# Graph layer with gathered messages: the residual prepared in the prologue, gather indices copied for four groups at once, another order of the last messages, the two edge paths exchanged

## The diff under test

x is loaded into z in three parts ahead of the h1 stores, and VectorE adds the bias in the prologue; GpSimd did that after the last gather. The indices of sixteen tiles (four groups) are copied at once into one of two buffers. In the last group VectorE's operations and its loads of window starts come in another order. The general path becomes the branch that is written first, and the path taken here the else branch, on ScalarE, TensorE and VectorE.

```diff
@@ -134,7 +134,7 @@
         a1 = sb("a1", [P, 2, KF * GE])
         e2 = sb("e2", [P, 2, TILES * F])
         msg = sb("msg", [P, 4, TILES * F])
-        idx_now = sb("idx_now", [P, 4, TILES], I32)
+        idx_now = sb("idx_now", [P, 2, UNROLL * TILES], I32)
         sel = sb("sel", [P, 2, TILES, WIN])
         agg = sb("agg", [P, KF, NP + WIN])
 
@@ -161,7 +161,8 @@
         o_loaded = sem("o_loaded")
         XT_CUTS = [0, 512, 1024, 2048, NP]
         xT_loaded = [sem(f"xT_loaded{i}") for i in range(4)]
-        x_loaded = sem("x_loaded")
+        X_CUTS = [0, 8, 12, NTILES]
+        x_loaded = [sem(f"x_loaded{i}") for i in range(3)]
         att_loaded = [sem(f"att_loaded{i}") for i in range(2)]
 
         consts_ready = sem("consts_ready")
@@ -268,6 +269,10 @@
             for c in range(2):
                 sp.dma_start(att[:, c, :], attrT[:, c * 2 * HE:(c + 1) * 2 * HE]).then_inc(att_loaded[c], 16)
             sp.dma_start(m2_sb[:, :, :], m2_W.rearrange("(k p) f -> p k f", p=P)).then_inc(m2_loaded, 16)
+            x_v = x.rearrange("(t p) f -> p t f", p=P)
+            for i in range(3):
+                a, b = X_CUTS[i], X_CUTS[i + 1]
+                sp.dma_start(z[:, a:b, :], x_v[:, a:b, :]).then_inc(x_loaded[i], 16)
 
             for u in range(UNITS):
                 n = min(2, NTILES - 2 * u)
@@ -284,7 +289,6 @@
                 for k in range(2):
                     attributes(q, k)
 
-            sp.dma_start(z[:, :, :], x.rearrange("(t p) f -> p t f", p=P)).then_inc(x_loaded, 16)
             sp.dma_start(o1_sb[:, :, :], o1_W.rearrange("(k p) f -> p k f", p=P)).then_inc(o_loaded, 16)
             sp.dma_start(o2_sb[:, :, :], o2_W.rearrange("(k p) f -> p k f", p=P)).then_inc(o_loaded, 16)
             with sp.Fori(4, NG // UNROLL) as q:
@@ -316,40 +320,41 @@
             nc.gpsimd.memset(agg[:, :, :], 0.0).then_inc(slow_added, 1)
             pool.wait_ge(edge_loaded, 48)
 
-            def copy_indices(g, k):
-
-                pool.tensor_copy(idx_now[:, k, :], src_sb[:, bass.ds(g * TILES, TILES)]).then_inc(idx_ready, 1)
-
-            def gather(g, k, q, last=False):
-
-                if positive(g - 3):
-                    pool.wait_ge(msg_read, g - 3)
-                if not last and positive(q + k // 3):
-
-                    pool.wait_ge(gathered[(k + 1) % 4], q * (16 * TILES) + k // 3 * 16 * TILES)
-                pool.wait_ge(idx_ready, g + 1)
-                if not last:
-                    copy_indices(g + 1, (k + 1) % 4)
+            BLOCK = UNROLL * TILES
+
+            def copy_indices(n, c):
+
+                pool.tensor_copy(idx_now[:, c, :], src_sb[:, bass.ds(n * BLOCK, BLOCK)]).then_inc(idx_ready, 1)
+
+            def gather(g, k, n, last=False):
+
+                if k % UNROLL == 0:
+                    pool.wait_ge(idx_ready, n + 1)
+                if k % UNROLL == 2 and not last:
+                    for i in range(UNROLL):
+                        if positive(n):
+                            pool.wait_ge(gathered[i], n * (16 * TILES))
+                    copy_indices(n + 1, 1 - k // UNROLL)
+                read = g - 3 if isinstance(g, int) else nc.snap(g - 3)
+                pool.wait_ge(h1_stored, 16 * UNITS)
+                if positive(read):
+                    pool.wait_ge(msg_read, read)
                 for j in range(TILES):
-                    pool.indirect_dma_start(msg[:, k, j * F:(j + 1) * F], None, h1_table,
-                                            bass.IndirectOffsetOnAxis(idx_now[:, k, j:j + 1], 0))\
-                        .then_inc(gathered[k], 16)
-
+                    i = k % UNROLL * TILES + j
+                    pool.indirect_dma_start(msg[:, k % UNROLL, j * F:(j + 1) * F], None, h1_table,
+                                            bass.IndirectOffsetOnAxis(idx_now[:, k // UNROLL, i:i + 1], 0))\
+                        .then_inc(gathered[k % UNROLL], 16)
+
+            turn = 2 * UNROLL
+            assert NG % turn == 0
             copy_indices(0, 0)
-            pool.wait_ge(h1_stored, 16 * UNITS)
-            for k in range(4):
-                gather(k, k, 0)
-            with pool.Fori(1, NG // UNROLL - 1) as q:
-                for k in range(4):
-                    gather(q * UNROLL + k, k, q)
-            for k in range(4):
-                gather(NG - UNROLL + k, k, NG // UNROLL - 1, last=(k == 3))
-
-            pool.wait_ge(x_loaded, 16)
-            pool.wait_ge(bias_loaded, 64)
-            for t in range(NTILES):
-                last = pool.tensor_tensor(z[:, t, :], z[:, t, :], o2_bias[:, :], ALU.add)
-            last.then_inc(xb_ready, 1)
+            for k in range(turn):
+                gather(k, k, k // UNROLL)
+            with pool.Fori(1, NG // turn - 1) as q:
+                for k in range(turn):
+                    gather(q * turn + k, k, q * 2 + k // UNROLL)
+            for k in range(turn):
+                gather(NG - turn + k, k, NG // UNROLL - 2 + k // UNROLL, last=(k >= UNROLL))
 
         @block.scalar
         def _(act):
@@ -446,10 +451,10 @@
                     copy_tiles(NG - 2, NG - 2)
                     copy_tiles(NG - 1, NG - 1)
 
-            with act.If(widest_span < WIN):
+            with act.If(widest_span > WIN - 1):
+                edges(False)
+            with act.Else():
                 edges(True)
-            with act.Else():
-                edges(False)
 
 
             def o_exp(c):
@@ -653,10 +658,10 @@
                 for s in range(NG - UNROLL, NG + 3 if fits else NG + 2):
                     step(s, s % UNROLL, fits, s // UNROLL)
 
-            with pe.If(widest_span < WIN):
+            with pe.If(widest_span > WIN - 1):
+                edges(False)
+            with pe.Else():
                 edges(True)
-            with pe.Else():
-                edges(False)
 
 
             def o1(c):
@@ -764,7 +769,16 @@
                                                op0=ALU.add, op1=ALU.max).then_inc(a1_ready, 1)
 
 
-            between = {6: square_cosine, H1_BEFORE_M1 + 1: lambda: clamp1(0, 0), H1_BEFORE_M1 + 2: lambda: act1(0, 0)}
+            def residual(i):
+
+                a, b = X_CUTS[i], X_CUTS[i + 1]
+                dve.wait_ge(x_loaded[i], 16)
+                nc.vector.tensor_tensor(z[:, a:b, :], z[:, a:b, :],
+                                        o2_bias[:, :].unsqueeze(1).to_broadcast([P, b - a, F]), ALU.add)\
+                  .then_inc(xb_ready, 1)
+
+            between = {6: square_cosine, H1_BEFORE_M1: lambda: residual(0),
+                       H1_BEFORE_M1 + 1: lambda: (clamp1(0, 0), residual(1)), H1_BEFORE_M1 + 2: lambda: act1(0, 0)}
             dve.wait_ge(bias_loaded, 64)
             for u in range(UNITS):
                 n = min(2, NTILES - 2 * u)
@@ -774,6 +788,7 @@
                                         aw_bias[:, :].unsqueeze(1).to_broadcast([P, n, F]), ALU.add).then_inc(h1_ready, 1)
                 if u in between:
                     between[u]()
+            residual(2)
 
             def clamp2(g, k, half=None):
                 dve.wait_ge(exp2_done, count(g, half))
@@ -884,23 +899,31 @@
             def last_messages(fits):
 
                 g, k = NG - 1, (NG - 1) % UNROLL
-                left = range(g - 3 if fits else g - 1, g + 1)
-                start = [dve.value_load(base_i[0:1, n:n + 1], min_val=0, max_val=N) for n in left] if fits else []
+
+                def window_start(n):
+                    return dve.value_load(base_i[0:1, n:n + 1], min_val=0, max_val=N) if fits else None
+
                 if fits:
                     match_own(g, k)
+                clamp2(g, k, 0)
+                first = window_start(g - 3)
+                clamp2(g, k, 1)
+                if fits:
                     place_own(g, k)
                     weigh_own(g, k)
-                    add_own(left[0], win_sum[left[0] % 2], start[0])
-                for half in range(2):
-                    clamp2(g, k, half)
-                for half in range(2):
-                    filt(g, k, half)
-                    message(g, k, g // UNROLL, half)
-                for i, n in enumerate(left):
-                    if not fits:
+                    add_own(g - 3, win_sum[(g - 3) % 2], first)
+                filt(g, k, 0)
+                starts = [window_start(g - 2)]
+                message(g, k, g // UNROLL, 0)
+                starts.append(window_start(g - 1))
+                filt(g, k, 1)
+                starts.append(window_start(g))
+                message(g, k, g // UNROLL, 1)
+                for i, n in enumerate((g - 2, g - 1, g)):
+                    if fits:
+                        add_own(n, win_sum[n % 2], starts[i])
+                    elif i > 0:
                         add_all(n, n % UNROLL)
-                    elif i > 0:
-                        add_own(n, win_sum[n % 2], start[i])
 
             dve.wait_ge(cut_ready, 1)
             dve.wait_ge(windows_ready, 1)
@@ -917,10 +940,10 @@
```

(8 more changed lines are left out.)

## What the kernel has to compute

```python
def reference(x, src, dst, edge_attr, edge_weight, ...):        # x 3125x256, 53125 edges, edge_attr 53125x50
    def layer(h, edge_index, edge_weight, edge_attr, aw_W, aw_b, m1_W, m1_b, m2_W, m2_b, o1_W, o1_b, o2_W, o2_b):
        h1 = h @ aw_W + aw_b
        C = 0.5 * (jnp.cos(edge_weight * (PI / 10.0)) + 1.0)
        Wf = ssp(ssp(edge_attr @ m1_W + m1_b) @ m2_W + m2_b)    # ssp(v) = softplus(v) - log 2
        msg = h1[src] * (Wf * C[:, None])
        agg = jax.ops.segment_sum(msg, dst, num_segments=n_nodes)
        return ssp(agg @ o1_W + o1_b) @ o2_W + o2_b
    return _layernorm(x + layer(x, ...), axis=-1)
```

## Baseline

| quantity | before |
|---|---|
| median of 3 runs (range) | 689.49 us (688.67 to 693.09) |
| profiled execution: its own time, its span | 689.88 us, 688.1 us |
| busy share: TensorE, VectorE, ScalarE, GpSimd | 95%, 91%, 86%, 71% |
| m2 matmuls (L542), share of the chain that ended last | 52% |
| load of x (L287): issued, size, issue to landing | 91.75 us, 3200 KB, 16.0 us |
| data moved from 0 to 20 us, and from 20 to 40 us | 281 and 182 GB/s |
| data moved from 90 to 100 and from 100 to 110 us | 274 and 335 GB/s |
| granted TensorE clock from 100 to 110 us, from 620 to 630 us | 0.72, 0.50 of full speed |

### Its profile

How to read it: one execution, slowest core, us unless ns; L and a number is a source line. 1 busy time by engine, 2 the same in 40 slices (tenths; PEclk the granted TensorE clock), 3 DMA queues, 4 the chain that set the end, 5 groups by cost and what they waited for, 6 DMA issues and landing times.

```text
span 688.1 us, 16158 instructions
## 1 busy us (share of the span) xinstructions
PE 651.3 (95%) x5264; PEld 490.0 (71%) x5264; DVE 623.8 (91%) x1095; ACT 594.6 (86%) x691; POOL 489.7 (71%) x554
## 2 busy tenths in 40 slices
PE   6989988999999999999999999999999999976992
PEld 5867766777777777777777777777777777753671
DVE  4569978999999999999999999999999999992785
ACT  2179978999999999999999999999999999961574
POOL 3068888878788878787888787878887878888000
PEclk9999998999999999999999999999999999996998
DMA  8643375434434343343434343443434343320022
GB/s 265 224 125 111 121 249 185 130 111 125 122 111 125 113 123 114 123 121 115 126 110 128 108 129 110 125 124 111 126 111 125 111 125 119 103 77 3 24 68 96
DMA packets 40759, 83.82 MB, mean 122 GB/s; under 512 B 8228, under 2 KB 19647, under 8 KB 40743
## 3 DMA queue, kind: packets, MB, share of 16 engines
q0 software_dynamic: 19968, 54.55, 26.0%
q1 hardware_dynamic: 20775, 29.07, 13.7%
HBM read 77.11 MB, written 6.48 MB: 121 GB/s over the span
## 4 chain that ended last, share of the span: by engine, by line
PE 87%; DVE 5%; ACT 3%; DMA 2%; issue 2%; DVEq 1%; POOL 0%; ACTq 0%; SPq 0%; POOLq 0%
PE psum L542 52%; PE psum L528 16%; PE psum L557 8%; PE psum L570 3%; PE psum L668 3%; PE psum L512 3%; PE psum L680 2%; DMA msg<-h_table,idx_now 1%; DMA xT_sb<-in_xT 1%; ACT e L375 1%; DVE msg L798 1%; DVE e L790 1%; DVE e L781 1%; DVE a L946 0%; DVE stats L961 0%
## 5 line engine op out<-in xcount | busy, mean ns | idle before, releaser
L334 POOL DMA_INDIRECT msg<-h_table,idx_now x416 | 441.7, 1062 | 112.2 <-issue 108.7
L542 PE MATMUL psum<-m_sb,a 128*128 128x256 f32 x1664 | 388.2, 386 | 1.4 <-ACT psum L389 1.2
L542 PEld LDWEIGHTS psum<-m_sb,a 128*128 128x128 f32 x1664 | 308.5, 190 | 50.3 <-issue 2.6
L798 DVE TENSOR_TENSOR msg<-e,msg 128x1024 f32<-128x1024 f32 (+1 forms) x105 | 127.4, 1214 | 5.3 <-DMA msg<-h_table,idx_now 5.0
L396 ACT ACTIVATE e<-e,half_one 128x1024 f32<-128x1024 f32 (+1 forms) x105 | 119.4, 1137 | 9.3 <-DVE e L781 9.2
L762 DVE SCALAR_TENSOR_TENSOR a<-psum,e 128x1024 f32<-128x1024 f32 x104 | 126.1, 1213 | 1.3 <-ACT e L375 1.2
L790 DVE SCALAR_TENSOR_TENSOR e<-psum,e 128x1024 f32<-128x1024 f32 (+1 forms) x105 | 126.7, 1206 | 0.6 <-ACT e L396 0.5
L375 ACT ACTIVATE e<-e,half_one 128x1024 f32<-128x1024 f32 x104 | 118.1, 1136 | 5.6 <-DVE e L754 5.6
L528 PE MATMUL psum<-att,m_sb 64*128 64x256 f32 x832 | 118.6, 404 | 4.0 <-ACT tiles_sb L404 4.0
L389 ACT ACTIVATE psum<-m_bias 128x1024 f32<-128x1024 f32 x104 | 106.8, 1028 | 14.5 <-PE psum L642 3.5
L370 ACT ACTIVATE e<-psum 128x1024 f32<-128x1024 f32 x104 | 106.5, 1024 | 14.1 <-PE psum L528 11.9
(11 more groups left out here) (71 smaller groups left out, 336.9 us busy)
## 6 DMA issues: line engine op xcount, KB each, us to landing
att<-in_attrT SPq DMA_DIRECT2D x52, 256.0 KB, 2.8
msg<-h_table,idx_now POOLq DMA_INDIRECT x416
z<-in_x SPq DMA_DIRECT2D x1, 3200.0 KB, 16.0
h_table<-h_sb SPq DMA_DIRECT2D x12, 256.0 KB, 3.0
out<-z SPq DMA_DIRECT2D x5, 512.0 KB
xT_sb<-in_xT SPq DMA_DIRECT2D x1, 1152.0 KB, 10.0
xT_sb<-in_xT SPq DMA_DIRECT2D x2, 512.0 KB, 6.6
xT_sb<-in_xT SPq DMA_DIRECT2D x1, 1024.0 KB, 8.0
```

Of the source, the lines that this page charges most:

```text
L334: pool.indirect_dma_start(msg[:, k, j * F:(j + 1) * F], None, h1_table, bass.IndirectOffsetOnAxis(idx_now[:, k, j:j + 1], 0))\
L542: last = nc.tensor.matmul(u2[b][:, h, j * F:(j + 1) * F], a1[:, b, e0:e0 + P], m2_sb[:, kf, :], start=False, stop=(kf == KF - 1), skip_gro ...
L798: nc.vector.tensor_tensor(rows, part(e2[:, k % 2, :], half), rows, ALU.mult).then_inc(msg_ready, 1)
```

## On the chip

Run time stayed within half a per cent, down by 0.47%.

| quantity | before | after |
|---|---|---|
| median (range), 12 runs each | 690.45 us (688.67 to 696.81) | 687.43 us (686.75 to 690.64) |
| ratio, 95% interval | | 0.9953 (0.9932 to 0.9975) |
| profiled execution: its own time, its span | 689.88, 688.1 us | 690.64, 688.8 us |
| TensorE's busy share | 95% | 94% |

The change made the kernel 0.5% faster where 1.2% was forecast (681 from 689.5 us). The profiled execution of the changed kernel is the slowest of its twelve, so its trace explains a span of 688.8 us; the 3 us between it and the median stand in no trace. Every ratio here compares, of either kernel, only the runs within 1.5% of that kernel's fastest.

What follows compares the result with a forecast made beforehand. The prediction took TensorE to set the edge loop's pace. From 689.5 us it took 6.7 (load of x), 2 (last messages) and 2 (exit), added 2.7 (prologue and jump): 681.5, called 681 us, range 677 to 686.

Steps and rivals of the forecast that it cites:

- The longer jump costs 0.7 us at the entry: Entry of the edge loop: the longer jump into the path taken may add 0.7 us.
- TensorE sets the pace, so GpSimd's time is worth nothing: Edge loop: m2 matmuls run back to back, 5.51 us per group, so sparing GpSimd time gains nothing.
- Moving the load of x out of the loop gives back 6.7 us: Edge loop: without x's 3.2 MB load holding up gathered rows, 5.40 + 1.33, about 6.7 us, come back.
- Two us of delay in the prologue: Prologue: VectorE's first two bias additions come between h1 evictions with little slack, costing an estimated 2 us.
- The h1 stores wait behind x, 9 us, and the time is 692 us (the rival): Prologue: x delays h1 stores and first gathers 9 us; no gain at the end, 692 us; no separate chance given.
- Falling through at the exit gives 2 us: Before the output stage: TensorE's 3.03 us wait, read as the jump over the unused path, shrinks by about 2 us.
- The new order of the last messages gives 2 us: Loop's end: interleaving address loads with ScalarE's work and removing GpSimd's additions should give about 2 us.
- Copying indices for four groups at once is worth nothing in the loop: Edge loop: fewer index copies on GpSimd gain nothing, since TensorE sets the pace.

## Afterwards

### Why the prediction was wrong

It forecast 681 us from 689.5; 687.43 us was measured, against 690.45 us for the kernel before beside it. **In the profiled executions the changed kernel gains 7.05 us in the loop by the early load of x and 4.1 us at its end, about as forecast, and gives back 11.92 us at the loop's entry, where 2.7 were forecast. The step of the sum that failed is the 0.7 us for the longer jump into the loop: it left TensorE idle for 6.1 us more. Behind it a premise failed too, that TensorE alone sets the pace: without the jump at the entry the same change takes 696.67 us (the path taken written first again) or 695.97 us (no branch at all), about 9 us more, because the loop then runs at the pace of GpSimd's gathers.**

- *The longer jump costs 0.7 us at the entry: the term that failed.* TensorE's two gaps there, 5.04 and 2.27 us, stand against 1.21 us before, so 6.1 us more. The first matmuls after them (m2 of group 0) took 6.85 us for 3.69 at a low clock, 3.16 us for which the sum had no term. With the paths exchanged alone, x late as before, the gaps were 4.41 and 1.42 us, 4.6 us more; with the old order of the paths (the path taken written first) or without a branch there were none beyond 1.21 us. The low clock is not the jump's alone: with x early and no jump that m2 still took 5.1 to 6.7 us, after TensorE had waited 2 us for VectorE. That the gaps are code being fetched is borne out by the instruction queues: from 34 to 56 us of the changed kernel they moved six packets, three of them within the gap of 5.04 us and a fourth as the second gap began; from 34 to 50 us of the kernel before, and still up to 56 us, they moved one, and one in each of the five kernels with x early and no jump there (two of the views, queue, kind: packets, MB, share):

```profile
q8 instruction: 3, 0.05, 0.9%
q14 instruction: 3, 0.02, 0.3%
```

```profile
q14 instruction: 1, 0.01, 0.2%
```

  The Trainium skill, page "Runtime: NRT & Kernel Launch", section "Instruction fetch mechanics", says that a taken branch to code outside the prefetched window forces a fetch before execution can go on. The trace agrees, with the 3.8 us at the entry that the wait for the biases does not cover and the second gap of 2.27 us; the page gives no price.

- *TensorE sets the pace, so GpSimd's time is worth nothing: the premise that failed.* "Back to back" was true of the state that the profiled loop was in, not of the kernel. GpSimd's own rows said that it ran without slack: idle for 0.3 us ahead of nearly each gather, and never waiting for a free buffer between 120 and 600 us. Two runs show that this matters, both with x early and the old order of the paths, where a group takes 5.641 us. A pause of 8.08 us put at the start of that loop made the kernel 4.4 us faster (692.28 us, 5.507 us per group). Leaving one gather of four out, with no pause and no jump at the entry, gave 681.4 us, also at 5.507 us per group. That this is the forecast's number is luck in part: the gap of 2.98 us at the exit was still there. In the changed kernel as measured the premise cost nothing in the loop (5.508 us per group), where the jump's stall had let the gathers get ahead: the first group's last gather ended 12.5 us before its message began, and from the ninth group on some 3.45 us remained.

- *Moving the load of x out of the loop gives back 6.7 us: right, as long as the gathers are ahead.* The stretch from the fifth group to the 102nd shrank by 7.05 us. But the hole of 7 us that the load had made in the loop had a use that the sum left out. While VectorE waited there, the gathers ran ahead: from then on a group's last gather ended 6.2 us before its message began (the lead) instead of 1.9, and the rest of the loop took 5.508 us per group. With x early and nothing else changed, no such hole came, the lead stayed at 1.92 us, VectorE waited 17.8 us for rows between 120 and 600 us, a group took 5.620 us, and the kernel took 696.49 us.

- *Two us of delay in the prologue: near.* TensorE's last prologue step came 2.66 us later. 1.42 us of it are a longer wait for VectorE, which now adds the bias in between (2.28, 1.22 and 3.62 us, where 2.5, 1.2 and 4.0 were forecast); the other 1.24 us are there before the first addition, in the wait for the transposed x. That second part may belong to this execution, the slowest of twelve: in five other kernels with x early the same step began at 35.89 to 37.70 us instead of 38.35.

- *The h1 stores wait behind x, 9 us, and the time is 692 us (the rival): not what happened.* The first gather began at 41.40 us for 38.06, 3.3 us later, and the first message of the changed kernel did not wait for rows.

- *Falling through at the exit gives 2 us: right.* The gap before the output stage fell from 3.03 to 0.59 us. Every kernel that jumped at its exit showed 2.98 to 3.31 us there, and every one that did not 0.59. The output stage itself gained another 0.91 us, nearly all in its first sixteen o1 matmuls (8.92 us before, 7.96 after), and that cannot be put down to the exit: without a branch they took 9.32 us, and with the pause and a jump at the exit 7.90.

- *The new order of the last messages gives 2 us: failed here.* From the start of the last m2 to the last window addition only 0.76 us were won, since the last group's first message waited 2.65 us for its rows. The order works where the gathers are ahead: with the pause at the start, hence a lead of 7.43 us in the loop, the stretch took 11.5 us instead of 15.0. That the whole end gained 4.1 us where 4 were forecast is therefore luck: 1.2 us are missing here, 0.4 us more came at the exit, and the output stage gave 0.9 us that had no term.

- *Copying indices for four groups at once is worth nothing in the loop: right for another reason.* With the old copies and early x the slow loop took 5.620 us per group, with the new ones 5.641: gathers, not copies, make up GpSimd's time.

Left open: why the exchanged paths alone spread from 691.76 to 709.24 us; and a lead of 1.92 us is no verdict in itself, since the profiled run of that kernel held 5.508 us with it and no wait. At that lead rows land just in time, and these runs show the loop going either way.

### What to carry to other kernels

Where two engines need nearly the same time per step, the profile shows the one that is behind in this run, and a stall elsewhere may be what keeps the other ahead: before removing a hole, look at what ran on during it, and how long ahead of its use each buffer is filled after it. Exchanging the paths of a branch moved a code fetch from the exit to the entry, where here it cost more. Price such a jump by the gap it leaves in a trace (here 2.4 us at the exit, and 4.6 and 6.1 us at the entry in two kernels) before deciding which path comes first.

### What the runs showed of the hardware

The length of a gather instruction depends on what VectorE does beside it. Of the gathers between 150 and 598 us of the kernel before, 163 took at most 1.0 us, and none of those overlapped a TENSOR_SCALAR of VectorE; 162 took 1.0 to 1.5 us and overlapped one for 0.68 us on average. In the slow loop (early x, old order of the paths) 38 took over 1.5 us and overlapped TENSOR_SCALARs for 1.66 us on average. Over all gathers from 120 to 600 us the mean was 1.103 us in the slow loop and 1.058 us before: 0.18 us more for four, where a group took 0.13 us longer. Timeline there, GpSimd and VectorE:

```profile
310.15 1.96 POOL L344 DMA_INDIRECT msg<-h_table,idx_now  x1 [0.30 <-PE psum L562]
...
310.40 0.68 DVE L796 TENSOR_SCALAR e<-e 128x1024 f32<-128x1024 f32 x1
...
311.21 0.68 DVE L759 TENSOR_SCALAR e<-e 128x1024 f32<-128x1024 f32 x1
...
311.81 0.32 DVE L836 TENSOR_SCALAR place<-iota,tile_off 128x64 f32<-128x64 f32 x1
```

The gather that began 0.25 us ahead of the first clamp ended as the last of the three did. The Trainium skill, page "SBUF — State Buffer", section "SBUF: two separate sides", says that some VectorE operations lock GpSimd out of a shared port for their whole length, so that it cannot write the descriptors of its loads. The overlaps agree, at 0.68 and 1.66 us. It would explain why the lead settles at fixed values (1.93, 3.45, 6.18 and 7.43 us) and why it decides GpSimd's pace, since it sets which gathers fall on which clamps; no run here moved the clamps, so this is argued and not shown.
